# Softmax attention: the causal mask of the row maxima is added by VectorE in the instruction that reduces, not by TensorE

## The edit

The mask tile is widened from 128 to 512 columns: zeros, with the triangle of -1e30 in the last 128. Each row block is now one matmul. VectorE adds the last w columns of the mask to a block of width w and takes the maximum of the sum in one `tensor_tensor_reduce`, which also writes the sum (bf16, not read by anything). The bank with two heads' 256-column blocks, reduced by one instruction before, takes two now.

```diff
-    g.mask_neg = sb("mask_neg", [128, 128], BF16)
+    g.mask_neg = sb("mask_neg", [128, T], BF16)
...
+        summed_rows = sb("summed_rows", [128, 3, T], BF16)
...
+                    def block(hl, j, col):
+                        w = 128 * (j + 1)
+                        return dve.tensor_tensor_reduce(summed_rows[:, n % 3, col:col + w], bank[:, col:col + w],
+                                                        g.mask_neg[:, T - w:T], 1.0, LOWEST, ALU.add, ALU.max,
+                                                        row_max[:, u % 2, j, hl:hl + 1])
+
                     if n == PP - 1:
-                        hl = ORDER[2 * k]
-                        dve.tensor_reduce(row_max[:, u % 2, 1, hl:hl + 3:2],
-                                          bank[:, :].rearrange("p (h s) -> p h s", h=2), axis=AX.X, op=ALU.max)\
-                            .then_inc(rows_reduced, 2)
-                        return
-                    hl = ORDER[2 * k + n // 2]
-                    if n % 2 == 0:
-                        dve.tensor_reduce(row_max[:, u % 2, 3, hl:hl + 1], bank[:, :], axis=AX.X, op=ALU.max)\
-                            .then_inc(rows_reduced, 2)
+                        block(ORDER[2 * k], 1, 0).then_inc(rows_reduced, 1)
+                        block(ORDER[2 * k + 1], 1, 256).then_inc(rows_reduced, 1)
+                    elif n % 2 == 0:
+                        block(ORDER[2 * k + n // 2], 3, 0).then_inc(rows_reduced, 2)
                     else:
-                        dve.tensor_reduce(row_max[:, u % 2, 2, hl:hl + 1], bank[:, 0:384], axis=AX.X,
-                                          op=ALU.max).then_inc(rows_reduced, 1)
-                        dve.tensor_reduce(row_max[:, u % 2, 0, hl:hl + 1], bank[:, 384:512], axis=AX.X,
-                                          op=ALU.max).then_inc(rows_reduced, 1)
+                        block(ORDER[2 * k + n // 2], 2, 0).then_inc(rows_reduced, 1)
+                        block(ORDER[2 * k + n // 2], 0, 384).then_inc(rows_reduced, 1)
...
-                    pe.matmul(bank[:, col:col + 128 * (j + 1)], qs[0:KROWS, hl, 128 * j:128 * j + 128],
-                              ks[0:KROWS, hl, 0:128 * (j + 1)], start=True, stop=False)
-                    return pe.matmul(bank[:, col + 128 * j:col + 128 * (j + 1)], g.ident_bf[:, :],
-                                     g.mask_neg[:, :], start=False, stop=True)
+                    return pe.matmul(bank[:, col:col + 128 * (j + 1)], qs[0:KROWS, hl, 128 * j:128 * j + 128],
+                                     ks[0:KROWS, hl, 0:128 * (j + 1)], start=True, stop=True)
```

More of the change, by code:

```diff
@@ L37 @@
 NEG = -1e30
+LOWEST = -3.4e38
 ORDER = [0, 2, 4, 6, 1, 3, 5, 7]
@@ L209, in _ @@
                                    base=0, pattern=[[-1, 128]], channel_multiplier=1).then_inc(idents, 1)
-                pool.affine_select(out=g.mask_neg[:, :], in_=g.mask_neg[:, :], compare_op=ALU.is_ge, fill=NEG,
+                diag = g.mask_neg[:, T - 128:T]
+                pool.affine_select(out=diag, in_=diag, compare_op=ALU.is_ge, fill=NEG,
                                    base=0, pattern=[[-1, 128]], channel_multiplier=1).then_inc(constants, 1)
```

## The computation

```python
qkv = jnp.einsum('btc,oc->bto', x, W) + b          # x is layer-normalised, C = 128
q, k, v = jnp.split(qkv, 3, axis=-1)               # 16 heads of 8 columns
att = jnp.einsum('bhtd,bhsd->bhts', q, k) / math.sqrt(D)
att = jnp.where(causal, att, -jnp.inf)             # T = 512
att = jax.nn.softmax(att, axis=-1)
y = jnp.einsum('bhts,bhsd->bhtd', att, v)
```

## The kernel as it stood

| | before |
|---|---|
| median of 3 runs | 1738.99 us |
| the profiled execution, its time | 1738.0 us |
| its span, first to last instruction | 1735.8 us |
| TensorE matmuls busy | 1629.0 us (94%) |
| VectorE busy | 1200.3 us (69%) |
| ScalarE busy | 926.7 us (53%) |
| GpSimd busy | 368.6 us (21%) |
| mean granted clock of TensorE | 0.973 |

### Profiler output for the unedited kernel

One profiled execution on the slowest core, in us unless ns is written; L12 is line 12 of the kernel. 1 busy time (PEld: TensorE's weight loads), 2 busy tenths in 40 slices (PEclk: granted clock), 3 DMA queues, 4 the chain that ended last, 5 costly groups with the idle time before them and its releaser, 6 DMA issues. The chain is left out here.

```text
span 1735.8 us, 41717 instructions
## 1 busy us (share of the span) xinstructions
PE 1629.0 (94%) x15789; PEld 1004.4 (58%) x15789; DVE 1200.3 (69%) x3119; ACT 926.7 (53%) x1458; POOL 368.6 (21%) x525
## 2 busy tenths in 40 slices
PE   1599999999999999699999799999999996999999
PEld 1355555555555554366666467777777775566665
DVE  5578777888888775477777455656565654777775
ACT  1167777777777777344443255555555552344443
POOL 5134444444444433200001000000000001000000
PEclk9789999999999999899999899999999998899999
DMA  3734444444444450000000000000000000000000
GB/s 59 141 71 65 64 66 61 61 64 64 67 59 66 64 64 6 1 1 0 0 0 0 1 2 2 2 2 2 2 2 3 2 2 2 1 25 0 24 24 25
DMA packets 59405, 50.74 MB, mean 29 GB/s; under 512 B 8019, under 2 KB 57702, under 8 KB 59238
## 3 DMA queue, kind: packets, MB, share of 16 engines
q1 hardware_dynamic: 57696, 47.36, 17.5%
q10 hardware_dynamic: 1542, 1.08, 0.4%
HBM read 5.68 MB, written 4.19 MB: 6 GB/s over the span
## 5 line engine op out<-in xcount | busy, mean ns | idle before, releaser
L487 ACT ACTIVATE probs<-ps_exp 128x512 f32<-128x512 f32 x640 | 367.1, 598 | 169.7 <-PE ps_exp L680 160.1
L654 PE MATMUL ps_max<-k_stack,q_stack 96*128 96x512 bf16 (+3 forms) x1024 | 275.6, 310 | 38.3 <-DMA k_stack<-parts 26.9
L1298 DVE TENSOR_TENSOR l_attn<-l_ps_attn,causal 128x1024 f32<-128x1024 f32 x128 | 156.8, 1225 | 167.5 <-PE l_ps_attn L1396 167.4
L680 PE MATMUL ps_exp<-q_stack,k_stack 99*128 99x512 bf16 (+3 forms) x1024 | 246.2, 302 | 4.6 <-ACT probs L487 3.3
L564 DVE TENSOR_REDUCE row_max<-ps_max 128x1 f32<-128x512 f32 x256 | 174.7, 682 | 68.3 <-PE ps_max L656 68.2
L931 ACT ACTIVATE f_silu<-f_ps_gate 128x512 f32<-128x512 f32 x160 | 95.6, 598 | 230.8 <-PE f_ps_gate L1078 230.4
L654 PEld LDWEIGHTS ps_max<-k_stack,q_stack 96*128 96x128 bf16 x1024 | 101.4, 99 | 202.2 <-DVE row_max L569 51.9
L1064 PEld LDWEIGHTS f_ps_out<-w_down,f_hidden 128*128 128x128 f32 x1280 | 165.7, 192 | 55.5 <-issue 39.0
L656 PE MATMUL ps_max<-mask_neg,ident_bf 128*128 128x128 bf16 x1024 | 197.1, 224 | 0.0
L716 PE MATMUL ps_pv<-probs,v_aug 128*32 128x512 f32 (+3 forms) x2048 | 190.3, 444 | 1.6 <-POOL probs L441 1.5
L567 DVE TENSOR_REDUCE row_max<-ps_max 128x1 f32<-128x384 f32 x256 | 141.0, 551 | 58.6 <-PE ps_max L656 56.3
(11 more groups left out here) (163 smaller groups left out, 2430.1 us busy)
## 6 DMA issues: line engine op xcount, KB each, us to landing
q_stack<-parts SPq DMA_DIRECT2D x288, 64.0 KB
k_stack<-parts SPq DMA_DIRECT2D x288, 64.0 KB
out_x<-x_all SPq DMA_DIRECT2D x3, 1024.0 KB, 5.1
x_all<-in_L_attn_a_x SPq DMA_DIRECT2D x1, 768.0 KB, 4.8
q_stack<-max_rows ACTq DMA_DIRECT2D x32, 24.0 KB
out_x<-x_all SPq DMA_DIRECT2D x1, 512.0 KB, 3.2
out_x<-x_all SPq DMA_DIRECT2D x2, 256.0 KB, 3.1
x_all<-in_L_attn_a_x ACTq DMA_DIRECT2D x1, 256.0 KB, 3.0
```

What stands on the lines that cost most here:

```text
L487: act.activation(dst, src, ACT.Exp, scale=SCALE).then_inc(exp_done, 1)
L654: pe.matmul(bank[:, col:col + 128 * (j + 1)], qs[0:KROWS, hl, 128 * j:128 * j + 128], ks[0:KROWS, hl, 0:128 * (j + 1)], start=True, stop=F ...
L680: return pe.matmul(bank[:, col:col + T - 128 * j], ks[0:MROWS, hl, 128 * j:128 * j + 128], qs[0:MROWS, hl, 128 * j:T], start=True, stop=True)
L1298: dve.tensor_tensor(attn[:, u % 2, k].rearrange("p r j t -> p (r j) t"), ps_attn[:, :, :].rearrange("p r (j t) -> p (r j) t", j=TILES), g. ...
```

## Forecast, written ahead of the run

VectorE was taken to bound the attention stretch: 121 us more work makes 625 us, and with an eighth idle 710 us, 30 us more than before; forecast 1768 us, range 1703 to 1840 us.

## On the chip

The kernel now needs 1.3% less time.

| | before | after |
|---|---|---|
| median | 1738.71 us (1735.69 to 1739.25) | 1716.51 us (1713.73 to 1718.21) |
| ratio, 95% interval | | 0.9874 (0.9857 to 0.9892) |
| the profiled execution, its time | 1738.0 us | 1713.73 us |
| its span | 1735.8 us | 1711.5 us |
| TensorE matmuls busy | 1629.0 us, 15789 instructions | 1585.2 us, 14765 instructions |

What follows compares the result with a forecast made beforehand.

Steps and rivals of the forecast that it cites:

- 56 us of TensorE's queue: Softmax attention: 1,024 mask matmuls removed, some 0.055 us of TensorE's queue each, 56 us in all, the most that can be won.
- sum and maximum would cost what the plain maximum costs: VectorE in softmax attention: sum and maximum cost 682 ns over 512 columns and 280 ns over 128, like plain maxima.
- two maxima of 256 columns cost 19 us more of VectorE: Joint maximum of two heads, 683 ns, becomes two blocks of 414 ns: 0.145 us more, 128 times, 19 us.
- the maximum is written out by an instruction of its own: VectorE: the maximum, held in an accumulator, was expected to need a separate instruction to write it, 1,024 in all.
- The step that failed: VectorE: each accumulator read priced at 0.10 us, the spacing behind the shortest instructions; 102 us for 1,024, or more.
- not by 121: VectorE's work from 40 to 720 us was to grow by 121 us to 625 us.
- VectorE at 92%: VectorE's 625 us would be 92% of the attention stretch's present length; TensorE's saving goes into waits, 30 us more.
- an eighth of the stretch: From 40 to 720 us, VectorE assumed still idle for an eighth, so the stretch takes 625 / 0.88 = 710 us.
- The strongest way to the other side: Rival: same instruction writes the maximum, VectorE grows 19 us only, 1704 us; chance of over 0.2% faster 0.30.
- The 35 us: In the rival case, about 35 of the 56 us of TensorE's queue in softmax attention come back.

## Looking back

### Why the prediction was wrong

The main cause of the outcome: the attention stage is paced by TensorE's queue, in which each of the 1,024 mask matmuls took about 0.06 us, and taking them out is worth 34.6 us; VectorE's side of the change gives back only some 12 us of it (34.6 - 22.2). With the mask matmuls left out and VectorE untouched the kernel took 1703.23 us; with both sides changed 1716.51 us, 22.2 us below the kernel before; and with as many matmuls put back at another place of TensorE's queue 1744.05 us. Forecast were 1768 us.

Point by point:

- The prediction said that the mask matmuls take 56 us of TensorE's queue and that this is the most to be won. That held nearly: the next matmul starts 0.059 us behind one in the median, which makes 60 us, and left out alone they bring 34.6 us. The rest goes into waits: with the mask matmuls out, TensorE's weight loads for the row scores wait 139.2 us for VectorE to clear the three banks, in place of 107.9, and those for the scores that exp reads 53.0 us for ScalarE, in place of 34.1.
- It said that sum and maximum would cost what the plain maximum costs. Right: 684 ns against 682 for 512 columns, and 0.610 us against 0.601 from start to start, with the read in it.
- It said that two maxima of 256 columns cost 19 us more of VectorE than the joint one. In busy time they cost 10.2 us, since the second starts before the shown time of the first is over; the 19 us added up shown durations. In the kernel's time the split is hardly to be seen: 1705.01 us with it against 1703.23 us without, both without mask matmuls.
- It said that the maximum is written out by an instruction of its own. Right: 1,024 reads of the accumulator. By the Trainium skill, page "VectorE: DVE Perf Modes", section "Two Vector instructions with no wait between them", an operation that also writes out its accumulator is two instructions; the trace agrees, with one read behind each of the 1,024 sums.
- **The step that failed: it put 0.10 us of VectorE's queue on each read of the maximum out of the accumulator, 102 us in all, or more.** That was the spacing behind a short arithmetic instruction. The read shows 82 ns of busy time, but it begins before the shown time of its sum is over, and the next block starts with it, not behind it: 0.48 us from a block of 384 columns to the next instruction with the read as without. In the mean a block and its read take 0.009 to 0.014 us more than the plain maximum. VectorE's busy time rose by 25.6 us in all, not by 121, and some 6 of these belong to the reads and blocks.
- It said that VectorE at 92% would hold TensorE back and cost 30 us net. The step is sound, only its input was not. With a real instruction of 0.10 us put ahead of each block the changed kernel took 1758.65 us: 42 us more than without, 20.4 us more than before the change, VectorE 89% busy. The price of the reads decided the sign. That VectorE would idle for an eighth of the stretch was a guess, which this run happens to bear out (11%).
- The strongest way to the other side was that the same instruction writes the maximum, that VectorE then grows by 19 us only and that about 35 of the 56 us come back: 1704 us. Its condition was not met, as the reads are instructions of their own, but its outcome was: they are so cheap that VectorE grew by 25.6 us. The 35 us came from no row, so it is in part luck that they met the 34.6 us of the kernel without mask matmuls. It missed that VectorE's growth takes some 12 us of them.

Why VectorE's price was small is not that VectorE is free. With its new instructions alone, the mask matmuls still in place, the kernel took 1738.85 us, the same as before: the price was hidden behind TensorE. Once TensorE is lighter VectorE's side costs some 12 us. A part of these, some 3 us and not clear of the noise, came from another instruction that the new pace moved beside a mask of GpSimd: with it issued one row tile earlier the changed kernel took 1713.0 us.

### What to carry to other kernels

Read an added instruction's price from start to start behind the kind of instruction that it will follow, not from its own duration or from another instruction's spacing; where no row shows it, work out both prices, and if the sign hangs on it let the chances say so. Where two engines pass a few banks back and forth, work moved from the fuller to the emptier one can pay, but less than its queue time: here 22 us of 56. The price on the emptier engine may show only once the fuller one's queue has been cut, so it has to be tried together with that. A gain from a shorter queue can be told from one of an earlier hand-over by putting the same instructions back elsewhere in the queue.

### What the runs showed of the hardware

- The fused sum and maximum runs over 512 columns, one input in PSUM and one bf16 input in SBUF, in 684 ns, with 82 ns for the read of the accumulator, which overlaps the end of the sum (shown to 312.77) and the start of the next instruction (312.70 for both).
- A tensor_scalar of 128x128 that took 0.34 us took 1.04 us where a GpSimd mask ran beside it, 13 times of 64 (9.3 us more, by 0.70 us each). Nothing in the change touches it: the new pace moved it onto the mask. With VectorE's new instructions but the mask matmuls still in place none took over 0.35 us, and moving it by one tile made all 64 short again. In the run with the added short instruction they were short too, but there 13 of the 32 tensor_tensor of 32 columns that cut the maxima into bf16 parts took 0.69 to 0.70 us in place of 0.19.
